# A decoder layer on eight cores: its table of the order of work, laid out anew

## The edit

Only the table is changed: the same entries, each once, in other steps, fields and places. In the opening, the tiny constants and the first splits change places, the loads TW/5 and TW/6 stand together, and bias reads (BR) and writes (BW) stand in other orders. In the body, entries move by a step or so: BR mostly earlier in group 0, loads of activations (TX) partly later, projections and bias steps within a few steps. In the last group WO/0@3 stands one step earlier, and the last steps have GB, HG, MO, MON, MOT and LN3 in a new order. Which bank an entry gets follows from the new order.

```diff
 STEPS = {
-    -7: (
-        "TX/0@0 TW/0@0 TC/0@0 TC/2@0 TC/1@0 TW/1@0 TW/2@0 TC/3@0 TW/3@0 TW/4@0 XS@0 RS/0@0 R/0@0 "
-        "SPLIT/0@0 SPLIT/1@0 CONST/0@0 TW/5@0 CONST/1@0 SPLIT/2@0 R/1@0",
-        "",
-        "",
-    ),
-    -6: ("Q/0@0 RS/1@0 C/0@0 BW/0@0", "RS/2@0 TW/6@0", ""),
-    -5: ("R/2@0", "SPLIT/3@0", ""),
-    -4: ("C/1@0 BW/1@0", "C/2@0 BW/2@0 SPLIT/4@0", "Q/1@0 R/3@0"),
-    -3: ("BR/0@0 K/0@0", "TX/1@0 C/3@0 BW/3@0", "SPLIT/5@0 K/1@0"),
-    -2: ("BR/1@0", "C/4@0 BW/4@0", "SPLIT/6@0 TW/7@0 TW/8@0"),
-    -1: ("BR/2@0", "SCORE Q/2@0 K/2@0", ""),
-    0: ("BR/3@0 V/0@0 TC/4@0", "XS@1 TX/2@0 RS/3@0 C/5@0 BW/5@0", "Q/3@0"),
-    1: ("BR/4@0 SCORE C/6@0 BW/6@0 R/0@1", "R/1@1 RS/0@1", "TC/6@0"),
-    2: ("BR/5@0 V/1@0 C/7@0 BW/7@0 K/3@0 WEIGH", "", "LDX@0"),
-    3: ("BR/6@0 SCORE SPLIT/7@0 TW/9@0 SPLIT/8@0 TW/10@0 C/0@1 BW/0@1", "C/1@1 BW/1@1 V/2@0", "TC/7@0"),
-    4: ("BR/7@0 RS/1@1 Q/0@1 SPLIT/9@0 TW/11@0", "R/2@1 RS/2@1 K/0@1 WEIGH", "SPLIT/10@0 TW/12@0"),
-    5: ("BR/0@1", "C/2@1 BW/2@1 SCORE CS@0 TX/3@0 Q/1@1", ""),
+    -7: (
+        "XS@0 TX/0@0 SPLIT/0@0 TW/0@0 TC/2@0 R/0@0 TC/0@0 TC/1@0 TW/1@0 TC/3@0 TW/2@0 CONST/0@0 TW/3@0 "
+        "TW/4@0 RS/0@0 SPLIT/1@0 RS/1@0",
+        "R/1@0 TW/5@0 TW/6@0 CONST/1@0 SPLIT/2@0",
+        "",
+    ),
+    -6: ("BW/0@0 Q/0@0 R/2@0", "C/0@0", ""),
+    -5: ("SPLIT/3@0", "BW/1@0", ""),
+    -4: ("RS/2@0 C/1@0 C/2@0", "SPLIT/4@0 Q/1@0 BR/0@0", "K/0@0 BW/2@0"),
+    -3: ("", "", "SPLIT/5@0 BR/1@0 TX/1@0 R/3@0"),
+    -2: ("C/3@0 BW/3@0 K/1@0 C/4@0", "", "TW/7@0"),
+    -1: ("SPLIT/6@0 BR/2@0 XS@1 TC/4@0 BW/4@0 K/2@0 BR/3@0 SCORE", "Q/2@0 C/5@0 BW/5@0 TW/8@0", "TX/2@0 V/0@0"),
+    0: ("", "BR/4@0 RS/3@0 BR/5@0 Q/3@0", ""),
+    1: ("SCORE C/6@0 R/0@1", "RS/0@1", "C/7@0"),
+    2: ("R/1@1", "C/0@1 BW/6@0 SPLIT/7@0 WEIGH", "LDX@0 V/1@0 SPLIT/8@0 BW/7@0 TC/6@0 BR/6@0 TW/9@0 K/3@0 TW/10@0"),
+    3: ("SCORE", "TC/7@0", "BW/0@1 Q/0@1"),
+    4: ("BR/7@0 BW/1@1 TW/11@0 C/1@1 RS/1@1 RS/2@1 K/0@1 R/2@1 WEIGH BW/2@1 SPLIT/9@0 TW/12@0 V/2@0", "", ""),
+    5: ("SPLIT/10@0", "BR/0@1 BR/1@1 BR/2@1 TW/13@0 C/2@1 CS@0 SCORE Q/1@1", "BW/3@1"),
...
-    8: ("BR/3@1 V/1@1 SPLIT/13@0 TW/15@0", "C/5@1 BW/5@1 R/3@1", "WEIGH SPLIT/14@0 TW/16@0 RS/3@1"),
-    9: ("BR/4@1 SCORE SPLIT/15@0 TW/17@0 K/2@1 SPLIT/16@0 TW/18@0", "WP/0@0 C/6@1 BW/6@1", "Q/2@1 C/7@1 BW/7@1"),
-    10: ("BR/5@1", "WP/1@0 WPN@0 Q/3@1 WPT@0 SPLIT/17@0", "WEIGH LN1@0"),
-    11: ("BR/6@1 V/2@1 XS@2 TX/4@0", "SCORE", "KX@0 SPLIT/18@0 X1T@0 K/3@1"),
-    12: ("BR/7@1", "WEIGH", ""),
+    8: ("SPLIT/13@0 TW/16@0 V/1@1 RS/3@1", "R/3@1", "WEIGH SPLIT/14@0 SPLIT/15@0"),
+    9: ("", "SCORE K/2@1 BR/4@1 BR/5@1 WP/0@0 TX/3@0 SPLIT/16@0 TW/17@0", ""),
+    10: ("", "Q/2@1 BW/6@1 C/6@1 WPN@0 WP/1@0 WPT@0 LN1@0 BW/7@1 Q/3@1 BR/6@1", "WEIGH"),
+    11: ("C/7@1 BR/7@1 SCORE SPLIT/17@0 V/2@1 TW/18@0 XS@2", "", "KX@0 K/3@1 X1T@0"),
+    12: ("WEIGH", "TX/4@0", ""),
...
-    33: ("", "SCORE", "WP/1@2"),
-    34: (
-        "FC/0@0 WPN@2 WPT@2 GB/0@0",
-        "FC/1@0 RS/1@3 R/2@3 LN1@2 WEIGH RS/2@3",
-        "FC/2@0 C/2@3 BW/2@3 X1L@2 HG/0@0 X1T@2",
-    ),
-    35: ("", "SCORE", "Q/1@3 K/0@3 C/3@3 BW/3@3"),
-    36: ("", "R/3@3 GB/1@0 WEIGH", "FC/3@0"),
+    33: ("SCORE WP/0@2 RS/2@3", "", "WP/1@2 BW/2@3"),
+    34: ("WPN@2 WPT@2 FC/0@0 BR/0@3 LN1@2 FC/1@0", "GB/0@0 WEIGH X1L@2", "BW/3@3 X1T@2 FC/2@0 C/2@3"),
+    35: ("SCORE HG/0@0", "BW/4@3 BR/1@3 K/0@3", ""),
+    36: ("", "C/3@3 Q/1@3 GB/1@0 WEIGH", ""),
...
-    61: ("", "SCORE", ""),
-    62: ("", "GB/0@2 WEIGH HG/0@2", "GB/1@2"),
-    63: ("WON/0@3", "WO/0@3 HG/1@2 WOT/0@3 FC/3@2 GB/2@2", "MO/0@2"),
-    64: ("", "", "LN2/0@3 GB/3@2 WEIGH X2T/0@3 MO/1@2 HG/2@2 HG/3@2"),
-    65: ("WON/1@3 GX/0@3", "", "WO/1@3"),
-    66: ("X2L/0@3 MO/2@2 RT/0@3", "", "MO/3@2 WOT/1@3 GA/0@3"),
-    67: ("FC/0@3 FC/1@3", "MON@2 X2T/1@3 LN2/1@3", "GX/1@3 GATE/0@3 GT/0@3 FC/2@3 X2L/1@3 RT/1@3 GB/0@3 GB/1@3"),
-    68: (
-        "HG/0@3 FC/3@3 GB/2@3 FC/4@3",
-        "FC/5@3 GA/1@3 GATE/1@3 HG/1@3 GT/1@3 HG/2@3 MO/0@3 GB/3@3 MOT@2 GB/4@3 FC/6@3 GB/5@3 HG/3@3",
-        "HG/4@3 MO/1@3 FC/7@3 GB/6@3 MO/2@3 HG/5@3 MO/3@3 LN3@2 HG/6@3 MON/0@3 MO/4@3 GB/7@3 HG/7@3 ST@2 "
-        "ST/0@3 MOT/0@3 MO/5@3 MON/1@3 MO/6@3 MOT/1@3 LN3/0@3 ST/1@3 LN3/1@3 MO/7@3",
-    ),
+    61: ("", "SCORE GB/0@2", ""),
+    62: ("WO/0@3 HG/0@2 GB/1@2", "WEIGH", ""),
+    63: ("", "WON/0@3 HG/1@2 WOT/0@3 FC/3@2 GB/2@2", "LN2/0@3"),
+    64: ("MO/0@2", "GB/3@2 WEIGH HG/2@2 X2T/0@3", "MO/1@2 HG/3@2"),
+    65: ("X2L/0@3", "WON/1@3", ""),
+    66: ("WOT/1@3", "WO/1@3 RT/0@3 MO/2@2 MO/3@2", ""),
+    67: (
+        "GX/0@3 LN2/1@3 GX/1@3",
+        "FC/0@3 X2T/1@3 FC/1@3 MON@2 GA/0@3 GATE/0@3",
+        "X2L/1@3 GT/0@3 RT/1@3 FC/2@3 GB/0@3 FC/3@3",
+    ),
+    68: (
+        "HG/0@3 GB/1@3 FC/4@3 GA/1@3",
+        "MO/0@3 GATE/1@3 GB/2@3 GT/1@3 FC/5@3 ST@2 MOT@2 HG/1@3 FC/6@3 GB/3@3 HG/2@3 MO/1@3 GB/4@3 GB/5@3 "
+        "HG/3@3 HG/4@3 FC/7@3 ST/0@3",
+        "GB/6@3 HG/5@3 HG/6@3 MO/2@3 ST/1@3 LN3@2 GB/7@3 HG/7@3 MON/0@3 MOT/0@3 MO/3@3 MO/4@3 MON/1@3 "
+        "MO/5@3 MOT/1@3 MO/6@3 MO/7@3 LN3/0@3 LN3/1@3",
+    ),
 }
```

More of the change, by code:

```diff
@@ new lines @@
+        "TW/4@0 RS/0@0 SPLIT/1@0 RS/1@0",
+        "R/1@0 TW/5@0 TW/6@0 CONST/1@0 SPLIT/2@0",
+        "",
+    ),
[53 rows of a table added]
+    47: ("SCORE", "", ""),
+    48: ("", "GX@1 VX@2 GA@1 GATE@1 WEIGH", ""),
+    49: ("SCORE WP/0@3", "", "GT@1 WP/1@3"),
+    50: ("", "WPN@3 WPT@3 FC/0@1", "WEIGH"),
+    51: ("LN1@3 TX/7@0 FC/1@1 GB/0@1 SCORE", "GB/1@1", "X1T@3"),
+    52: ("FC/2@1 X1L@3 WEIGH HG/0@1", "CS@3", "HG/1@1 GB/2@1"),
+    53: ("SCORE QX@3", "HG/2@1 FC/3@1", ""),
+    54: ("MO/0@1 WEIGH KX@3", "", ""),
@@ new lines @@
+    55: ("GB/3@1 HG/3@1 MO/1@1 SCORE", "", "MO/2@1"),
+    56: ("MO/3@1 WEIGH", "MON@1", ""),
+    57: ("MOT@1 WO@2 WON@2 SCORE WOT@2", "LN2@2 VX@3", "ST@1 X2T@2 X2L@2"),
+    58: ("LN3@1 WEIGH", "", ""),
+    59: ("SCORE", "RT@2", ""),
+    60: ("GA@2", "FC/0@2 GX@2 GATE@2 FC/1@2 WEIGH", "FC/2@2 GT@2"),
+    61: ("", "SCORE GB/0@2", ""),
+    62: ("WO/0@3 HG/0@2 GB/1@2", "WEIGH", ""),
+    63: ("", "WON/0@3 HG/1@2 WOT/0@3 FC/3@2 GB/2@2", "LN2/0@3"),
+    64: ("MO/0@2", "GB/3@2 WEIGH HG/2@2 X2T/0@3", "MO/1@2 HG/3@2"),
```

## The program it belongs to

```python
def attn(X):                                   # 16 heads of 64
    Q, K, V = X @ Wq + bq, X @ Wk, X @ Wv
    R = X @ Wr + br                            # 10 numbers for each head and token
    extra = einsum('bhtn,ntp->bhtp', R, b_nd[:, t - p])   # bias by distance
    W = softmax(Q @ K.T / 8 + causal + extra)
    return (W @ V) @ Wproj + bproj
def moe(x):                                    # 8 experts of 128, the two best of each token
    gates = softmax of the top 2 of x @ w_gate.T, zero elsewhere
    return sum_e gates[e] * (gelu(x @ w_fc[e].T) @ w_proj[e].T)
x = layernorm(x + attn(x))
x = layernorm(x + xattn(x, ctx))               # 16 heads of 16, causal
x = layernorm(x + moe(x))
```

## Baseline

| | |
|---|---|
| time, median of 3 runs | 346.2 us (345.34 to 347.99) |
| the profiled execution | 347.66 us; spans of its cores 341.3 to 345.8 us |
| TensorE matmul busy | 318.4 us (92%) |
| VectorE busy | 236.7 us (68%) |
| ScalarE busy | 200.2 us (58%) |
| GpSimd busy | 123.3 us (36%) |
| HBM read and written | 19.96 and 9.70 MB |
| chain that ended last | TensorE 61%, VectorE 12%, DMA 9%, issue 7%, GpSimd 5%, ScalarE 5% |

### Profiler output for the unedited kernel

How to read it: one execution, slowest core, us unless ns; L and a number is a source line. 1 busy time by engine, 2 the same in 40 slices (tenths; PEclk the granted TensorE clock), 3 DMA queues, 4 the chain that set the end, 5 groups by cost and what they waited for, 6 DMA issues and landing times.

```text
span 345.8 us, 8486 instructions; the slowest of 8 cores (341.3 to 345.8 us)
## 1 busy us (share of the span) xinstructions
PE 318.4 (92%) x2852; PEld 287.7 (83%) x2852; DVE 236.7 (68%) x978; ACT 200.2 (58%) x690; POOL 123.3 (36%) x137
## 2 busy tenths in 40 slices
PE   1589999999999999999999999999899998979994
PEld 1378898997888898899878999989798996869993
DVE  0566877657865687648847676776867779774775
ACT  0767768647666388366635895286549844771210
POOL 2025444212433234333312335343515534345232
PEclk9899999999999999999999999999999999989999
DMA  7758797955302035142100242143000000000001
GB/s 176 266 186 192 220 258 211 247 135 166 100 2 64 31 124 139 55 120 94 63 3 0 70 120 79 46 121 96 2 0 3 2 1 17 18 0 2 1 2 61
DMA packets 19031, 30.19 MB, mean 87 GB/s; under 512 B 2230, under 2 KB 8886, under 8 KB 18990
## 3 DMA queue, kind: packets, MB, share of 16 engines
q1 hardware_dynamic: 18990, 29.67, 30.0%
HBM read 19.96 MB, written 9.70 MB: 86 GB/s over the span
## 4 chain that ended last, share of the span: by engine, by line
PE 61%; DVE 12%; DMA 9%; issue 7%; POOL 5%; ACT 5%; SPq 1%; DVEq 0%; POOLq 0%; ACTq 0%
PE ps_f L571 8%; PE ps_f L573 7%; PE ps_f L572 7%; PE ps_t L801 7%; PE ps_mo L641 6%; PE ps_s L786 6%; PE ps_mo L627 5%; PE ps_av L830 3%; POOL prob L1357 3%; PE ps_av L824 3%; DMA at<-in_wq 3%; DMA bias_scratch<-c_s 3%; ACT prob L936 2%; DMA bias<-bias_scratch 2%; DMA x<-in_wpj_t 2%
## 5 line engine op out<-in xcount | busy, mean ns | idle before, releaser
L936 ACT ACTIVATE prob<-prob,low 128x128 f32<-128x128 f32 x256 | 99.7, 391 | 66.4 <-DVE low L1249 65.9
L1357 POOL TENSOR_TENSOR prob<-prob,inv 128x512 f32<-128x512 f32 x64 | 68.2, 1065 | 134.8 <-DVE inv L1258 134.7
L1269 DVE COPY prob_t<-ps_t 128x512 f32<-128x512 f32 x64 | 43.9, 686 | 16.9 <-PE ps_t L801 15.0
L936 ACT ACTIVATION_READ_ACCUMULATOR prob<-prob,low 128x1 f32 x256 | 47.9, 187 | 0.0
L801 PE MATMUL ps_t<-const,prob 128*128 128x128 f32 x256 | 40.7, 281 | 4.9 <-POOL prob L1357 4.2
L801 PEld LDWEIGHTS ps_t<-const,prob 128*128 128x128 f32 x256 | 27.9, 140 | 12.6 <-POOL prob L1357 8.6
L1249 DVE CUSTOM_DVE_ANT_0 prob<-ps_s,bias 128x128 f32<-128x128 f32 x128 | 29.3, 284 | 10.1 <-PE ps_s L786 9.7
L1249 DVE CUSTOM_DVE_ANT_0 prob<-ps_s,const 128x128 f32<-128x128 f32 x128 | 29.5, 286 | 8.9 <-PE ps_s L786 8.6
L641 PE MATMUL ps_mo<-wp_s,at 128*128 128x256 f32 x128 | 29.3, 381 | 0.7 <-ACT at L953 0.7
L641 PEld LDWEIGHTS ps_mo<-wp_s,at 128*128 128x128 f32 x128 | 23.7, 190 | 4.1 <-ACT at L953 0.9
L1066 DVE TENSOR_TENSOR c_s<-const,ps_f 128x512 f32<-128x512 f32 x32 | 21.6, 677 | 7.9 <-PE ps_f L682 5.1
(11 more groups left out here) (192 smaller groups left out, 894.1 us busy)
## 6 DMA issues: line engine op xcount, KB each, us to landing
bias_scratch<-c_s SPq DMA_DIRECT2D x32, 264.0 KB, 2.6
bias<-bias_scratch SPq DMA_DIRECT2D x32, 256.0 KB, 4.0
raw<-in_x_t SPq DMA_DIRECT2D x4, 256.0 KB, 3.6
at<-in_wv SPq DMA_DIRECT2D x2, 512.0 KB, 5.1
raw<-in_ctx_t SPq DMA_DIRECT2D x4, 256.0 KB, 2.9
wp_s<-in_wproj SPq DMA_DIRECT2D x2, 512.0 KB, 5.8
xn<-in_x SPq DMA_DIRECT2D x4, 256.0 KB, 3.2
x<-in_wfc_t SPq DMA_DIRECT2D x4, 256.0 KB, 5.1
```

The lines of the kernel that those rows point to most:

```text
L936: nc.scalar.activation(p[:, h * T:(h + 1) * T], p[:, h * T:(h + 1) * T], ACT.Exp, bias=low[k % 2][:, h:h + 1], scale=-1.0, accum_out=total ...
L1269: nc.vector.tensor_copy(prob_t[k % 2][:, :], TP[:, :]).then_inc(prob_out[kind], 1)
L1357: nc.gpsimd.tensor_tensor(p, p, inv[k % 2][:, :].unsqueeze(2).to_broadcast([P, 4, T]), ALU.mult).then_inc(normed[kind], 1)
```

## Measured

Change in run time: -0.41%.

| | before | after |
|---|---|---|
| time, median | 347.55 us (20 runs) | 345.94 us (20 runs) |
| ratio to before | | 0.9959, 95% interval 0.9942 to 0.9976 |
| profiled execution | 347.66 us | 345.83 us |
| spans of its cores | 341.3 to 345.8 us | 340.0 to 344.0 us |
| matmul busy on the slowest core | 318.4 us | 317.1 us |

What follows compares the result with a forecast made beforehand. The prediction took TensorE to bound the kernel, so only its idle time could be won: 0.7 + 0.8 + 1.2 + 0.5 = 3.2 us, from 346.2 to 343.0 us, range 338.0 to 349.0.

Steps and rivals of the forecast that it cites:

- a shorter hole at 304 to 312 us: Last group: first output projection a step earlier, with the group before's matmuls as filler, wins 1.2 us of TensorE's idle time.
- the earlier last expert steps: End of the kernel: GB/7 and HG/7, now ahead of MON/0, may win 0.5 us.
- The chain behind the last matmul: Tail behind the last matmul, about 5 us idle: a chain of data up to the last y at 343.28 us, said to stay.
- The opening: Start of the kernel: 0.7 us gain for the opening and 0.8 us up to 100 us; the first weights' wait stays.
- The first c_s: Opening, VectorE: first c_s result, at 18.88 us before, may come 0.7 us earlier as the second r_st pair moves ahead.
- The bias: Opening: bias reads issued earlier should shorten the 5.85 us read in the chain.
- strongest way to slower: Body: a badly placed entry, such as a bias read blocking the queue, opens several 1 us TensorE waits; about 350 us.

## Looking back

### Why the prediction was right in direction and too large

*What bounds the kernel.* It said that TensorE bounds it and that a change of order can only win or lose its idle time. The first half is right: TensorE is busy with matmuls for 318.4 of 345.8 us. The second left out the clock: in one profiled execution each, idle time fell by 0.5 us in the mean of the cores, of the 1.4 us (0.9959, 0.9942 to 0.9976) that the time fell; and the slowest core before has 1.3 us more matmul busy time than the slowest after, and its clock was halved for a short while at 307.7 us.

*The tail.* It counted 1.2 us for a shorter hole at 304 to 312 us and 0.5 us for the earlier last expert steps, 1.7 us together. With the new order in the last eight steps alone the kernel was 1.6 us faster (0.9955, 0.9930 to 0.9980). The sum holds, its parts only in part, so that it holds is partly luck. Two waits near 304 us went from 0.97 and 1.2 us to 0.43 and 0.2 to 0.6 us, and with new waits of 0.31 and 0.34 us counted TensorE's idle time fell by 0.7 us net; a mean clock of 0.9946 instead of 0.9929 is an estimated 0.6 us more, which the forecast had not counted. The 0.5 us did not come: the last expert matmuls now wait 0.34 us for hg, a wait that the kernel before did not have.

*The chain behind the last matmul.* It was said to stay. Right: 4.9 us in both.

*The opening: the step that failed.* It counted "0.7 us for the opening and 0.8 us up to 100 us" as gains. With the new order in steps -7 to 12 alone the kernel is 1.2 us slower (1.0035, 1.0009 to 1.0061), so 1.5 us of gain were 1.2 us of loss. The first c_s, forecast 0.7 us earlier, started 0.9 us later in the mean of the cores (17.7 to 18.6 us): on seven of eight cores VectorE idled before it, 0.75 to 3.29 us, waiting for TensorE. The bias did come earlier (the copy of slot 0 starts 1.2 us sooner on the median core), but TensorE was 9.1 to 9.4 us busy of each 10 there and had little to win. What it missed is what a new order does in queues that run in order. In the trace of core 6 the bias read placed ahead holds up a bias write, C/0@1 one step early then holds VectorE for 2.76 us, and the copy behind it makes TensorE wait 1.42 us. The bias reads issued in the first 60 us did not land faster either, 5.0 us in the median of all cores against 4.8. The forecast named this very mechanism, a bias read that blocks the writes behind it until a mask has been made, as its strongest way to slower, though in the body and at about 350 us. The traces show it in the opening, where all changes together cost 1.2 us and not 4 us; that TensorE's other work covers most of such a wait is argued.

*The body: not counted.* It put nothing on steps 13 to 60 and placed most of the idle time elsewhere. TensorE's idle time between 100 and 260 us of its work fell from 3.6 to 1.5 us on every core. In time, body and tail together gave 2.5 us (0.9927, 0.9903 to 0.9950), the tail alone 1.6 us, so the body about 1.0 us, with intervals that overlap.

*The sum.* The new opening alone cost 1.2 us and all behind it alone gave 2.5 us; together -1.3 us, where the full change measured -1.4 us. **The main cause of the outcome is this exchange: steps 13 to 68 are worth 2.5 us, and the new opening gives 1.2 us of it back.** With steps 1 to 12 of before put back and all else new, the kernel ran at 0.9916 (0.9885 to 0.9947), so the loss is made in steps 1 to 12; whether the rest of the opening costs anything is open within 1 us. Of these twelve steps no single entry was isolated: putting back steps 1 to 3 alone, C/0@1 among them, gave 0.9949 (0.9922 to 0.9977), which cannot be told from the full change; a wait of TensorE of 0.48 us, for r_st, was gone, but the turn of slot 3 waited 0.90 us on every core, 0.8 us in the mean before that edit. That the late write and the load for SPLIT/16 are the two culprits is read from traces, not shown by an edit, and which entries make the 1.2 us stays open.

*Range and chances.* The 345.94 us lie inside 338.0 to 349.0; the chance of within 1%, where the result lies, was put below that of faster by over 1% (0.37 and 0.43), though the forecast's own 3.2 us are 0.9% of 346.2 us.

### What to carry to other kernels

When only the order changes, book no gain from a transfer that arrives earlier until the row of the busiest engine there shows a wait for it; look at what each moved entry must wait for, and what stands behind it on its own queue. Moving such an entry a step later is no sure cure: with steps 1 to 3 of before, C/0@1 a step later among them, the time was that of the full change. And judge a large reordering by cutting it at steps where both orders have done the same entries, but for the few that move with the cut: the good and the bad part can be taken apart, and here the better kernel is not the changed one (0.9959) but the changed one with steps 1 to 12 (0.9916) or the whole opening (0.9927) of before.

### What the runs showed of the hardware

- From about 100 us on the cores run alike: the wait of TensorE at the turn of slot 47, near 242 us, was 0.77 us on all eight cores before, and 0.55 us on all eight after. In the opening they differ: the idle time summed up to 90 us of work is 11.5 to 14.9 us before and 11.5 to 16.6 us after. The clock sets them apart later, too.
- With the new opening alone the mean core grew by 0.6 us and the slowest, which is the metric, by 1.4 us. That a cost in the opening counts more than its mean is only hinted at: the slowest core lay 2.1 us above the mean one in the runs of before beside it and 3.0 us with the new opening, but 2.7 us in the other set of runs of before.
- In the profiled executions TensorE's clock is at one of two levels, 2.4 and 1.2 GHz. Between 289 and 311 us TensorE never idles over 1.3 us at a time, and still it fell to the lower for a short while on three of eight cores in the profiled execution before, and on one after. With the old last eight steps it fell there on 9 of 16 cores of two kernels, with the new ones on 8 of 48 cores of six. The slowest core of before shows it as a granted clock of 0.79 in the stretch 304 to 312 us, where TensorE waited 0.97 and 1.20 us within 3 us; the slowest of after has 1.00 there, with waits of 0.43, 0.25 and 0.31 us.
- On core 6 of after, bias writes of 264 KB took 4.4 to 6.1 us from issue to landing between 30 and 50 us, against a median of 2.7 us over all cores and the whole kernel. The DMA engines are 84 and 88% busy there (slowest core), and 17 to 28% from 100 to 250 us.
